# Expert pieces on ScalarE's queue, a stationary gate, groups of 5 and 3 batches, and a combine dealt by pairs

## The chip, the core and the metric

The kernel runs on one core of a Trainium2 chip. TensorE (PE) multiplies matrices, VectorE (DVE), ScalarE (ACT) and GpSimd (POOL) work on rows, and SyncE (SP) issues most of the transfers. Each engine works through its own list in order; semaphores tie the lists together. The metric is the device time of one execution in microseconds, lower is better; three runs of the kernel before took 975.7 to 980.3 us, median 976.93 us.

## The reference, cut to what matters

One decoder layer over 8 batches of 224 rows of width 512, in float32: self attention with a Gaussian prior, cross attention over a context, and a mixture of eight experts of which each row uses the best two. Each part ends in a residual sum and a layer norm.

```
x = layernorm(x + self_attention(x))              # 16 heads of 32
x = layernorm(x + cross_attention(x, ctx))        # causal
logits = x @ Wg.T + bg                            # 8 experts
vals, idx = top_k(logits, 2);  w = softmax(vals)
all_out = einsum('nd,ehd->neh', x, We) + be       # every expert
out = sum(all_out[idx] * w)                       # two per row
x = layernorm(x + out)
```

## The kernel before, in words

**Steps.** A batch's self attention is one step and its cross attention another: steps 0 to 7 are self, 8 to 15 cross. A step has 16 slots, one for each head, and each engine's list is written slot by slot. In slot n DVE adds the bias and takes the maximum of head n (`dve_bias_max`), ACT takes its exponential, POOL scales it, and PE turns the probabilities three slots later. In the same slots PE runs pieces of the output of two steps back and of the projections of the next step (`fill_slots`). Every product is made of three passes over a high and a low part (`three_passes`), each pass a matmul in fp32r. SP stacks queries and keys of each half of the heads with 12 small transfers (`stack_unit`), and loads sources, residuals and masks.

**Expert pieces.** The weights of expert 0 are split into a high and a low part late in the layer. Those of experts 1 to 7 are split ahead, in pieces of a quarter expert: a load into a stage, the high part on ACT (L878), the low part on DVE or POOL (L884), and a store of both parts to DRAM. Steps 1 to 5 split experts 3 to 7 and steps 11 and 12 experts 1 and 2, four pieces a step (`split_of`). All loads (`load_split`) and stores stand in SP's list: loads of pieces 0 and 1 behind the second stack of the step, those of 2 and 3 behind the stores of 0 and 1. ACT takes the pieces ahead of heads 4, 5, 11 and 12; DVE and POOL follow in slots 6, 7, 13 and 14.

**Gate and places.** In steps 11 to 15 the finished cross rows are turned (`pe_turn_rows`), and `pe_logits` multiplies them with the gate: the rows are stationary (112 columns loaded), the gate moves (8 columns), 24 matmuls for a batch. `dve_gate` then finds the two best experts in six links. A group of batches is placed together: `pe_rank` counts, `dve_place` gives each pair of row and expert its place (16 links), `row_hot` and `tokens` are one-hot tables, and `pe_index` multiplies them into the list of rows of each tile. Group 0 has 6 batches and 28 tiles of 128 rows, group 1 has 2 batches and 14 tiles (`GATE_TILES`, `MOE_TILES`). Batch 5 is gated and group 0 placed inside step 15, in slots 11 to 17 of DVE's list. POOL makes the 24 `row_hot` planes of group 0 after its last head, one instruction for each.

**Experts.** For each of the 42 tiles j: POOL gathers 128 rows from DRAM (`gather`, four tiles ahead), PE turns them (L1527), ACT and DVE make the high and the low part (`hi`, L1583; `lo`, L1674), PE multiplies them with the tile's expert (12 matmuls of 512 columns), DVE adds the bias (`add_bias`, L1689), and POOL scatters the rows to DRAM (L1635). PE's first product waits for experts 0 to 5.

**Combine.** From tile 32 on, one 112-row tile of the output is combined beside each expert tile: DVE adds the two weighted results to the residual and measures the row (`combine`, L1711 to L1715), POOL works out scale and shift in four small instructions (`rstd_of`, L1649 to L1654), ACT applies them (`normalise`, L1593), SP stores the tile. In iteration j the lists read:

```
DVE   lo(j+1)  combine(j-32)  add_bias(j)
POOL  gather(j+4)  scatter(j)  rstd_of(j-33)
ACT   hi(j+1)  normalise(j-33)
```

The six tiles that are left come after the loop. SP loads their results four at a time; the last four (12 to 15) are of group 1 and wait for the last scatter.

Of the kernel before, what the change touches and what calls it, by code (L numbers as in the profile page):

```python
# [30 lines left out]
H, HD = 16, 32  # L31
# [8 lines left out]
FIRST = 6  # L40
# [6 lines left out]
COMBINE_AT = MOE_AT[1] + 4  # L47
# [16 lines left out]
              "rows": {("y", 0): 0, ("y", 1): 0, ("c", 0): 1, ("c", 1): 1, ("x", 0): 2, ("x", 1): 2, ("l", 0): 9}}  # L64
OUT_SLOTS = {False: (2, 5), True: (3, 6)}
ATT_SLOT = {False: (3, 5), True: (5, 7)}
GATE_SLOT = 10
GATE_OPS = 6
PLACE_LINKS = 14
PLACE_AT = {14: (0, 4), 15: (4, 9), 16: (9, 13), 17: (13, 16)}  # L70
# [39 lines left out]
SPLIT_HI, SPLIT_LO = {4: 0, 5: 1, 11: 2, 12: 3}, {6: 0, 7: 1, 13: 2, 14: 3}  # L110

def fill_pieces(nxt, with_output, with_rows=False):
    pieces = []
    if nxt:
        for what in ("y",) * with_rows + (("c", "x") if nxt == "cross" else ("x",)):
            pieces += [(what, f, 0, 4 * T) for f in range(2)]
        if with_rows:
            pieces += [("l", 0, 0, S)]
# [20 lines left out]
def fill_slots(nxt, with_output, with_rows):  # L140
# [7 lines left out]
    for what, f, m, cost in pieces:  # L148
        if what in ("y", "c", "x", "l"):
# [11 lines left out]
def last_fill_slots():  # L161
# [3 lines left out]
    for what, n, fs in (("y", 0, (0, 1)), ("o", 1, (0, 1)), ("o", 2, (2, 3)), ("l", 7, (0,)), ("Y", 9, (0, 1)),  # L165
                        ("L", 10, (0,)), ("O", 10, (0, 1)), ("O", 11, (2, 3)), ("r", 13, (0,))):
# [33 lines left out]
def decoder_layer(nc, a, out):  # L200
    with ExitStack() as ctx:
# [33 lines left out]
        gate_w = sb("gate_w", [P, 2, KC, NE], F32R)  # L235
# [55 lines left out]
        def behind(floats, *tensors):  # L291
# [16 lines left out]
            3 * SLOT, ("x2_early", [P, 2, KC, S], F32R), ("late_stage", [P, 2, 2, D], F32R), ("tables_f", [T, 2, T], F32))  # L308
        early_stage, gate_raw = behind(5 * SLOT + 2 * KC * S + NT * D, ("early_stage", [P, 2, 2, D], F32R), ("gate_raw", [P, KC, NE], F32))
# [15 lines left out]
        x2_late, *late_places = behind(BLOCK, ("x2_late", [P, 2, KC, S], F32R), *place_tensors(1))  # L325
# [7 lines left out]
        def x2t(b):  # L333

            return x2_early if b < FIRST else x2_late

# [36 lines left out]
        experts_in, last_in = sem("experts_in"), {e: sem(f"expert_in{e}") for e in (6, 7)}  # L373
# [7 lines left out]
        row_hot_ready, tokens_step = sem("row_hot_ready"), sem("tokens_step")  # L381
# [111 lines left out]
        def rows_bank(b, f):  # L493

            return (proj_bank if b < FIRST else score_bank)[f]

        def pe_turn_rows(pe, b, f):
# [6 lines left out]
            elif b == 5:  # L504
                pe.wait_ge(rows_added, 2 * (B + 5) + f + 1)
            elif b == 6:
# [10 lines left out]
        def logits_bank(b):  # L517

            return value_bank[1] if b < FIRST else proj_bank[0]

        def pe_logits(pe, b):
# [5 lines left out]
            if b < FIRST - 1:  # L527
                pe.wait_ge(att_lo, 2 * (b + ROWS_BEHIND))
            elif b == FIRST:
                pe.wait_ge(rows_added, 2 * STEPS)  # L530
            for t in range(NT):
                last = run(three_passes(logits_bank(b)[0:T, t * NE:t * NE + NE], lambda hl, c: x2t(b)[:, hl, c, t * T:t * T + T],
                                        lambda hl, c: gate_w[:, hl, c, :]))
            last.then_inc(logits_full, 1)

        def rank_spot(g):
# [4 lines left out]
            return bank[0:T, NT * NE:(NT + tiles) * NE], bank[0:T, (NT + tiles) * NE:(NT + tiles + 1) * NE]  # L541

        def pe_rank(pe, g):
# [6 lines left out]
            pe.wait_ge(chosen_ready, hi // NT)  # L550
            nc.tensor.matmul(ranks, before[:, :], chosen[:, lo * NE:hi * NE], start=True, stop=False)
# [9 lines left out]
        def pe_index(pe, g):  # L561
# [3 lines left out]
            pe.wait_ge(row_hot_ready, g + 1)  # L565
            pe.wait_ge(tokens_step, 3 * g + 3)
# [122 lines left out]
        def pe_piece(pe, i, kinds, piece):  # L689
# [9 lines left out]
            elif what == "o":  # L699
                pe_output_piece(pe, i - 2, before2, f, m, (x_lo, i * 2 + 3) if nxt else (y_lo, 2 * (FIRST - 2) + 1))  # L700
            elif what == "O":
                pe_output_piece(pe, i - 1, before, f, m, (y_lo, 2 * (FIRST - 1) + 1))
            elif what in ("y", "Y"):
                pe_turn_rows(pe, i - ROWS_BEHIND + (what == "Y"), f)
            elif what in ("l", "L"):
                pe_logits(pe, i - ROWS_BEHIND + (what == "L"))
            elif what == "r":
                pe_rank(pe, 0)

        def pe_step(pe, i, kinds):  # L710
            before2, before, kind, nxt = kinds
            pieces, _ = schedule(i, nxt, before2)
            for n in range(H if nxt else DRAIN):
# [18 lines left out]
                if n == H + 1:  # L732
                    pe_last_output(pe, 0)

# [126 lines left out]
        def split_of(i):  # L861

            if not isinstance(i, int):
                return i - 1, i + 2, 0
            if 1 <= i <= 5:
                return i - 1, i + 2, 0
            if i in (B + 3, B + 4):
                return i - B + 2, i - B - 2, 1
            return None  # L870

        def is_self(i):
            return not isinstance(i, int) or i < B

        def act_split_expert(act, i, c):
            u, _, n = split_of(i)
            act.wait_ge(split_in[c % 2], u * 32 + c // 2 * 16 + 16)
            nc.scalar.activation(stages[n][:, c % 2, 0, :], raw_stages[n][:, c % 2, 1, :], ACT.Copy).then_inc(split_hi, 1)  # L878

        def split_expert_lo(eng, i, c, which):  # L880
            u, _, n = split_of(i)
            eng.wait_ge(split_hi, u * 4 + c + 1)
            e = nc.vector if which == "dve" else nc.gpsimd
            e.tensor_tensor(stages[n][:, c % 2, 1, :], raw_stages[n][:, c % 2, 1, :], stages[n][:, c % 2, 0, :],  # L884
                            ALU.subtract).then_inc(split_lo[which], 1)

        def load_split(sp, i, c):
            u, e, n = split_of(i)
            if c >= 2 or not (isinstance(i, int) and u == 0):
                sp.wait_ge(split_out[c % 2], u * 32 + c // 2 * 16)  # L890
            src = a["experts"][bass.ds(e, 1), :, c, :].rearrange("a p d -> p (a d)")
            sp.dma_start(raw_stages[n][:, c % 2, 1, :], src).then_inc(split_in[c % 2], 16)

        def store_split(sp, i, c):
            u, e, n = split_of(i)
            sp.wait_ge(split_lo[("dve", "pool")[c % 2]], u * 2 + c // 2 + 1)
            dst = split_dram[bass.ds(e - 1, 1), :, :, c, :].rearrange("a p h d -> p (a h) d")
            sp.dma_start(dst, stages[n][:, c % 2, :, :].bitcast(F32)).then_inc(split_out[c % 2], 16)
# [12 lines left out]
        def fill_done(eng, i, nxt, what, f, is_act):  # L911
# [7 lines left out]
            elif what in ("y", "Y"):  # L919
                rows_split(eng, i - ROWS_BEHIND + (what == "Y"), f, is_act)  # L920

# [13 lines left out]
        def act_step(act, i, kinds):  # L935
            before2, before, kind, nxt = kinds
            _, end = schedule(i, nxt, before2)
            for n in range(H if nxt else DRAIN):
                for m in HI_AT.get((i, n), []) if isinstance(i, int) else []:
                    act_weight_hi(act, m)  # L940
                if split_of(i) and n in SPLIT_HI:
# [112 lines left out]
        def dve_gate(dve, b, k):  # L1054
# [5 lines left out]
            if k == 0:  # L1060
                dve.wait_ge(logits_full, b + 1)
                nc.vector.tensor_tensor(
                    logits[:, :, :], logits_bank(b)[0:T, 0:NT * NE].rearrange("p (t e) -> p t e", e=NE),
# [91 lines left out]
        def dve_row_hot(dve, g):  # L1155
            pairs = 2 * (GATE_TILES[g][1] - GATE_TILES[g][0])
            dve.wait_ge(place_step, g * PLACE_LINKS + 13)
            nc.vector.tensor_tensor(row_hot[g][:, :, :], iota[0:T, :].rearrange("p (a b) -> p a b", a=1).broadcast_to((T, pairs, P)),
                                    each(row_f[g][:, 0:pairs], pairs, P), ALU.is_equal).then_inc(row_hot_ready, 1)
# [31 lines left out]
        def dve_step(dve, i, kinds):  # L1191
            before2, before, kind, nxt = kinds
            _, end = schedule(i, nxt, before2)
            for n in range(H if nxt else DRAIN):
# [5 lines left out]
                if split_of(i) and n in SPLIT_LO and SPLIT_LO[n] % 2 == 0:  # L1200
# [31 lines left out]
                if isinstance(i, int) and i == B + 2 and n < 4:  # L1232
                    dve_tables(dve, n)
                if rows_turned_in(i):
                    if nxt:
                        dve_gate(dve, i - ROWS_BEHIND, n - GATE_SLOT)
                if not nxt:
                    for b, first in ((FIRST - 2, 8), (FIRST - 1, 11)):
                        for k in (2 * (n - first), 2 * (n - first) + 1):
                            dve_gate(dve, b, k)  # L1240
                    for k in range(*PLACE_AT.get(n, (0, 0))):
                        dve_place(dve, 0, k)
                    if n == H + 2:
                        dve_tokens(dve, 0)
# [662 lines left out]
```

## Time and profile before

| what | us |
|---|---|
| median of three runs | 976.93 |
| the profiled execution | 980.41 |
| its span | 978.4 |
| PE busy in the span | 820.9 (84%) |
| DVE, ACT, POOL busy | 580.7, 473.2, 465.0 |

### The profile page before, as it was taken

To read this page: it belongs to the slowest core of one execution; us is meant where nothing else is said; L and a number is where in the kernel's file an instruction comes from. 1 tells how busy PE (TensorE), PEld (TensorE's weight loads), DVE (VectorE), ACT (ScalarE), POOL (GpSimd) and SP (SyncE) were. 2 spreads that over 40 slices of the span, in tenths; PEclk is the share of its full clock that TensorE was granted. 3 is DMA by queue.
4 is the path that set the end of the run, shared out by engine and by line. 5 is a ranking of instruction groups with operands and counts; after the bars stand their busy time and mean duration, and the time that the engine had idled before them with its cause. 6 is when DMAs were issued, how large, how long until landed. Compare 5 with 4: busy or idle time off the path is not lost. (4 is left out here: it accounts for less than half of the span.)

```text
span 978.4 us, 19659 instructions
## 1 busy us (share of the span) xinstructions
PE 820.9 (84%) x5920; PEld 685.6 (70%) x5920; DVE 580.7 (59%) x2250; ACT 473.2 (48%) x1502; POOL 465.0 (48%) x687
## 2 busy tenths in 40 slices
PE   4789889899989999999979799999954999996630
PEld 4668668777778788877868687887833888874420
DVE  4356566656567677777656658676362464454353
ACT  4466656566576675766645555656421111111121
POOL 0173636445364553655626264553365355544343
PEclk9798999999999999999989989999676999997765
DMA  6675556565766566576365755436935544474445
GB/s 191 155 184 132 176 147 184 163 188 173 205 176 173 131 187 164 138 178 196 88 176 163 185 150 154 120 89 192 385 149 225 172 162 162 162 234 133 156 153 139
DMA packets 83225, 166.08 MB, mean 170 GB/s; under 512 B 14592, under 2 KB 39520, under 8 KB 81984
## 3 DMA queue, kind: packets, MB, share of 16 engines
q1 hardware_dynamic: 76416, 142.95, 51.3%
q0 software_dynamic: 6720, 22.03, 6.6%
q8 instruction: 45, 0.74, 0.3%
q14 instruction: 44, 0.36, 0.1%
HBM read 75.24 MB, written 36.70 MB: 114 GB/s over the span
## 5 line engine op out<-in xcount | busy, mean ns | idle before, releaser
L838 ACT ACTIVATE probs<-probs,neg_max 112x224 f32<-112x224 f32 (+1 forms) x512 | 228.8, 450 | 70.4 <-DVE neg_max L984 69.2
L1258 POOL TENSOR_TENSOR probs<-probs,recip 112x448 f32<-112x448 f32 x128 | 119.1, 934 | 186.1 <-DVE recip L1006 186.1
L1255 POOL TENSOR_TENSOR probs<-probs,recip 112x112 f32<-112x112 f32 (+1 forms) x256 | 114.9, 472 | 168.8 <-DVE recip L1006 168.8
L984 DVE CUSTOM_DVE_ANT_0 probs<-score_bank,late_bias 112x224 f32<-112x224 f32 (+1 forms) x384 | 126.2, 366 | 99.1 <-PE turn_bank L638 97.8
L456 PE MATMUL proj_bank<-src_x,weights 128*128 128x224 f32 x1152 | 161.0, 292 | 10.5 <-DVE weights L817 4.2
L456 PEld LDWEIGHTS proj_bank<-src_x,weights 128*128 128x128 f32 x1152 | 147.1, 205 | 14.7 <-issue 10.6
L638 PE MATMUL turn_bank<-ident,probs 112*112 112x112 f32 x896 | 134.8, 268 | 21.8 <-ACT probs_t L850 13.4
L638 PEld LDWEIGHTS turn_bank<-ident,probs 112*112 112x112 f32 x896 | 96.2, 137 | 27.4 <-issue 8.7
L626 PE MATMUL score_bank<-stack 96*112 96x224 f32 (+1 forms) x512 | 101.5, 281 | 9.0 <-DVE neg_max L984 6.4
L456 PE MATMUL proj_bank<-weights,attended 128*112 128x512 f32 x384 | 105.0, 416 | 3.0 <-DVE src_x L745 2.0
L852 DVE COPY probs_t<-turn_bank 112x448 f32<-112x448 f32 (+1 forms) x192 | 107.3, 559 | 0.0
L626 PEld LDWEIGHTS score_bank<-stack 96*112 96x112 f32 x512 | 83.7, 184 | 23.3 <-DVE neg_max L984 7.2
L838 ACT ACTIVATION_READ_ACCUMULATOR probs<-probs,neg_max 112x1 f32 x512 | 97.2, 190 | 0.0
L456 PEld LDWEIGHTS proj_bank<-weights,attended 128*112 128x112 f32 x384 | 66.7, 182 | 29.3 <-issue 7.5
L456 PE MATMUL value_bank<-experts,xt_odd 128*128 x252 | 73.1, 446 | 15.1 <-DVE xt_odd L1674 15.0
L1635 POOL DMA_INDIRECT y_rows<-y_out,to_row x42 | 42.4, 1009 | 88.7 <-DVE y_out L1689 88.7
L456 PE MATMUL value_bank<-experts,xt_even 128*128 x252 | 72.4, 443 | 8.3 <-DVE xt_even L1674 7.7
L456 PEld LDWEIGHTS value_bank<-experts,xt_odd 128*128 128x128 f32 x252 | 52.3, 215 | 27.7 <-issue 16.5
L456 PEld LDWEIGHTS value_bank<-experts,xt_even 128*128 128x128 f32 x252 | 52.5, 215 | 21.1 <-issue 9.7
L456 PE MATMUL proj_bank<-weights,src_x 128*112 128x512 f32 x192 | 57.5, 428 | 8.4 <-DVE qk L746 8.4
L1689 DVE TENSOR_TENSOR y_out<-value_bank,be_rows 128x512 f32<-128x512 f32 x42 | 29.0, 691 | 54.0 <-PE value_bank L456 47.5
L456 PE MATMUL proj_bank<-src_c,weights 128*128 128x224 f32 x384 | 54.5, 295 | 5.9 <-DVE rows L1016 5.9
(160 smaller groups left out, 1310.1 us busy)
## 6 DMA issues: line engine op xcount, KB each, us to landing
stack<-qk SPq DMA_DIRECT2D x384, 112.0 KB, 2.2
experts<-split_experts SPq DMA_DIRECT2D x7, 2048.0 KB, 13.5
split_experts<-early_stage SPq DMA_DIRECT2D x20, 512.0 KB, 3.7
values<-values_next SPq DMA_DIRECT2D x32, 224.0 KB, 4.6
x_rows<-rows SPq DMA_DIRECT2D x16, 448.0 KB, 3.6
comb_y<-y_rows SPq DMA_DIRECT2D x16, 448.0 KB, 6.0
raw_early_stage<-in_experts SPq DMA_DIRECT2D x20, 256.0 KB, 4.3
split_experts<-late_stage SPq DMA_DIRECT2D x8, 512.0 KB, 3.8
```

The lines of the kernel that those rows point to most:

```text
L456: last = nc.tensor.matmul(ps, lhs, rhs, start=first, stop=end)
L626: last = nc.tensor.matmul(score_bank[n % 2][0:T, qt * S:qt * S + w], st[:, j, 0, o + qt * T:o + qt * T + T], st[:, j, 1, o:o + w], start=T ...
L638: last = nc.tensor.transpose(turn_bank[n % 2][0:T, o:o + T], probs[:, n % P_RING, qt, kt * T:kt * T + T], ident[0:T, 0:T])
L838: last = nc.scalar.activation(probs[:, r, qt, 0:w], probs[:, r, qt, 0:w], ACT.Exp, bias=neg_max[:, r, qt:qt + 1], scale=-1.0, accum_out=ro ...
L852: nc.vector.tensor_copy(probs_t[:, n % T_RING, 0:w], turn_bank[n % 2][0:T, 0:w]).then_inc(copied_dve, 1)
L984: last = nc.vector.tensor_tensor_reduce(probs[:, r, qt, 0:w], score_bank[n % 2][0:T, qt * S:qt * S + w], bias[:, qt, 0:w], -SCALE, -MASKED ...
L1255: last = nc.gpsimd.tensor_tensor(probs[:, r, qt, 0:w], probs[:, r, qt, 0:w], recip[:, r, qt:qt + 1].broadcast_to((T, w)), ALU.mult)
L1258: last = nc.gpsimd.tensor_tensor(probs[:, r], probs[:, r], recip[:, r, :].rearrange("p (a b) -> p a b", b=1).broadcast_to((T, NT, S)), ALU ...
L1635: nc.gpsimd.indirect_dma_start(y_dram[:, :], bass.IndirectOffsetOnAxis(ap=to_row[:, j:j + 1], axis=0), y_out[:, j % Y_RING, :], None).then ...
L1689: nc.vector.tensor_tensor(y_out[:, j % Y_RING, :], value_bank[j % 2][:, :], be_rows[:, bass.ds(e, 1), :].rearrange("p a d -> p (a d)"), AL ...
```

## The change

Constants: `FIRST` goes from 6 to 5 (the groups become 5 and 3 batches, 25 and 18 tiles, 43 in all); `EARLY = 6` keeps what `FIRST` meant for banks and buffers. `MOE_AT`, `place_tensors` and the rest follow.

**Expert pieces.** Loads move from SP's list to ACT's, two or three slots ahead of use; each waits, on ACT, until the stage's last store has landed. The low parts come one slot later. Experts 1 and 2 are spread over steps 11 to 14, two pieces each.

```diff
-SPLIT_HI, SPLIT_LO = {4: 0, 5: 1, 11: 2, 12: 3}, {6: 0, 7: 1, 13: 2, 14: 3}
+SPLIT_IN, SPLIT_HI, SPLIT_LO = {2: 0, 3: 1, 10: 2, 11: 3}, {6: 0, 7: 1, 13: 2, 14: 3}, {7: 0, 8: 1, 14: 2, 15: 3}
...
+        def act_load_split(act, i, c):
+            done, e, first, _, zone = split_of(i)
+            if c >= 2 or not (isinstance(i, int) and i == 1):
+                act.wait_ge(split_out[c % 2], (done + c // 2) * 16)
...
+            act.dma_start(raw_stages[zone][:, c % 2, 1, :], src).then_inc(split_in[c % 2], 16)
...
-            if split_of(i):
-                load_split(sp, i, 0)
-                load_split(sp, i, 1)
...
-                for c in range(2, 4):
-                    load_split(sp, i, c)
```

**Gate.** The gate's high and low part are stationary together (16 columns) and a batch's 224 rows move: 8 matmuls. ACT copies the 16 x 224 result to SBUF (`act_logits`), and two small matmuls with a constant add the two halves and turn the result back (`pe_fold`), one or two slots later.

```diff
+            for n in range(2 * KC):
+                last = nc.tensor.matmul(logits_bank(b)[0:2 * NE, 0:S], gate_w[:, n // 2, :, :].rearrange("p h e -> p (h e)"),
+                                        x2t(b)[:, n % 2, n // 2, :], start=n == 0, stop=n == 2 * KC - 1)
...
+            for t in range(NT):
+                last = nc.tensor.matmul(logits_bank(b)[0:T, S + t * NE:S + t * NE + NE], logits_t(b)[:, t * T:t * T + T],
+                                        fold[:, :], start=True, stop=True)
```

**Places in the last step.** With batch 4 the last of group 0, its logits move from slot 7 to slot 4, the count to slot 10, the place links from slots 14 to 17 to slots 11 to 14. POOL makes 8 of 20 `row_hot` planes, DVE the other 12 in one instruction in slot 15, `tokens` in slot 16; `pe_index` and `dve_index` move from the expert part into slots 18 and 19. Batch 5 is gated in slots 13 to 18 for group 1. SP's load of expert 3, and the residual, bias and store behind it in SP's list, wait for batch 5's folded logits (slot 14) instead of its logits (slot 10).

```diff
-PLACE_AT = {14: (0, 4), 15: (4, 9), 16: (9, 13), 17: (13, 16)}
+PLACE_AT = {11: (0, 4), 12: (4, 8), 13: (8, 12), 14: (12, 16)}
+POOL_HOTS = 8
...
+                    if n == H - 1:
+                        dve_row_hot(dve, 0)
+                        for k in range(2):
+                            dve_gate(dve, EARLY - 1, k)
+                    if n == H:
+                        dve_tokens(dve, 0)
...
+                if n == H + 2:
+                    pe_index(pe, 0)
```

**Experts and combine.** The first product waits for its own expert only; each expert is announced by itself. Tile 0 is turned ahead of batch 6's rows. Group 1's gate, count, places and index stand one or two tiles later. Output tiles are combined beside two of every three expert tiles from tile 28 on, scale and shift are made for two tiles at once, and both are normalised one iteration later, behind `hi` of the following tile. SP loads the results of tiles 14 and 15 between the last stores.

```diff
-COMBINE_AT = MOE_AT[1] + 4
+COMBINE_AT = MOE_AT[1] + 3
+COMBINED = {COMBINE_AT + 3 * t // 2: t for t in range(GATE_TILES[0][1])}
...
-                if COMBINE_AT <= j:
-                    combine(j - COMBINE_AT)
+                if j in COMBINED:
+                    combine(COMBINED[j])
...
-                if COMBINE_AT < j:
-                    rstd_of(j - COMBINE_AT - 1)
+                if COMBINED.get(j, 0) % NT:
+                    rstd_of(COMBINED[j] // NT)
...
-                if COMBINE_AT < j:
-                    normalise(j - COMBINE_AT - 1)
+                if j - 1 in COMBINED and COMBINED[j - 1] % NT:
+                    normalise(COMBINED[j - 1] // NT)
```

## Rows read from the trace of the kernel before

**Rows 1.** Stretches: us; PE, PEld, DVE, ACT, POOL busy; PEclk; DMA; GB/s.

```profile
81.90:295.60 213.70, 190.64 (x1539) 158.92 (x1538) 136.80 (x565) 136.02 (x449) 103.73 (x111) 0.97 0.64 180
295.60:332.90 37.30, 37.08 (x315) 31.20 (x314) 26.49 (x113) 25.41 (x87) 18.54 (x21) 1.00 0.53 138
489.00:588.20 99.20, 87.09 (x674) 75.16 (x673) 60.38 (x281) 51.61 (x177) 45.73 (x82) 0.90 0.62 170
588.20:670.40 82.20, 79.19 (x674) 68.45 (x674) 59.65 (x277) 47.77 (x170) 39.67 (x78) 0.98 0.47 121
```

**Rows 2.** The same view: row_hot; tiles 0 to 27; tiles 32 to 41.

```profile
722.60:738.10 15.50, 4.11 (x30) 2.76 (x29) 3.52 (x5) 2.51 (x4) 15.50 (x26) 0.72 0.31 116
755.70:855.40 99.70, 99.39 (x521) 82.26 (x521) 48.08 (x119) 19.01 (x34) 53.34 (x56) 0.97 0.49 163
869.50:945.40 75.90, 50.46 (x156) 38.19 (x156) 36.28 (x60) 11.08 (x17) 26.26 (x48) 0.73 0.47 149
```

**Rows 3.** Chain that ended last: start, us, what.

```profile
689.77 18.91 DMA x_rows<-rows
...
743.38 10.77 DMA rows_x<-x_rows,from_row
...
852.41 2.78 PE value_bank L456 x12
...
855.63 2.79 PE value_bank L456 x12
...
945.42 1.33 POOL y_rows L1635
...
954.70 5.04 DMA comb_y<-y_rows
```

**Rows 4.** Waits, whole run: us in total, times, longest.

```profile
ACT early_stage L878 <- DMA raw_early_stage<-in_experts: 34.1, 15, 6.8
ACT late_stage L878 <- DMA raw_late_stage<-in_experts: 14.3, 4, 6.9
```

**Rows 5.** Timeline, step 4 into 5: start, us, engine, line, [idle before].

```profile
251.95 0.94 POOL L1258 TENSOR_TENSOR probs<-probs,recip 112x448 f32<-112x448 f32 x1 [1.90 <-DVE recip L1006]
...
253.57 7.81 SPq L1363 DMA_DIRECT2D stack<-qk  x12
...
261.68 0.89 SPq L892 DMA_DIRECT2D raw_early_stage<-in_experts  x2
...
265.97 0.63 ACT L878 ACTIVATE early_stage<-raw_early_stage 128x512 fp32r<-128x512 f32 x1 [6.30 <-DMA raw_early_stage<-in_experts]
```

**Rows 6.** DMA issues: count, KB each, median us to landing.

```profile
split_experts<-early_stage SPq DMA_DIRECT2D x20, 512.0 KB, 3.7
...
y_rows<-y_out,to_row POOLq DMA_INDIRECT x42, 2.7
```

**Rows 7.** Timeline: a batch's logits in step 14; projections.

```profile
650.81 2.50 PE L456 MATMUL value_bank<-gate_w,x_early 128*112 128x8 f32 x24
...
666.85 2.25 PE L456 MATMUL proj_bank<-src_x,weights 128*128 128x224 f32 x18
```

**Rows 8.** Line 1158: ns min/median/max.

```profile
L1158 DVE TENSOR_TENSOR row_hot<-iota,row_f x1: 1215/1215/1215, 801.8 to 801.8; 112x1024 bf16<-112x1024 f32 x1
```

**Rows 9.** Timeline: one tile with a combine, from lo to lo.

```profile
884.69 0.69 DVE L1674 TENSOR_TENSOR xt_odd<-turn_bank,xt_odd 128x512 fp32r<-128x512 f32 x1 [4.17 <-ACT xt_odd L1583]
...
888.44 0.69 DVE L1689 TENSOR_TENSOR y_out<-value_bank,be_rows 128x512 f32<-128x512 f32 x1 [0.67 <-issue]
...
889.41 1.02 POOL L1635 DMA_INDIRECT y_rows<-y_out,to_row  x1 [4.85 <-DVE y_out L1689]
...
892.02 0.81 ACT L1593 ACTIVATE comb_x<-comb_x,m_shift,m_rstd 112x512 f32<-112x512 f32 x1 [7.36 <-POOL m_shift L1654]
...
892.74 0.58 ACT L1583 ACTIVATE xt_even<-turn_bank 128x512 fp32r<-128x512 f32 x1
...
893.34 0.69 DVE L1674 TENSOR_TENSOR xt_even<-turn_bank,xt_even 128x512 fp32r<-128x512 f32 x1 [4.21 <-ACT xt_even L1583]
```

More of the change, by code:

```diff
@@ new lines, in split_of, with split_chunk @@
+            return None
+        def split_chunk(i, n, table):
+            if not split_of(i):
+                return None
+            c = table.get(n)
+            return c if c is not None and c < split_of(i)[3] else None
+        def act_load_split(act, i, c):
+            done, e, first, _, zone = split_of(i)
+            if c >= 2 or not (isinstance(i, int) and i == 1):
+                act.wait_ge(split_out[c % 2], (done + c // 2) * 16)
+            if isinstance(i, int) and i == B + 3:
+                act.wait_ge(o_full, 2 * B)
+            src = a["experts"][bass.ds(e, 1), :, first + c, :].rearrange("a p d -> p (a d)")
+            act.dma_start(raw_stages[zone][:, c % 2, 1, :], src).then_inc(split_in[c % 2], 16)
@@ L885, in split_expert_lo @@
                             ALU.subtract).then_inc(split_lo[which], 1)
[L887 to L892, printed above, removed]
         def store_split(sp, i, c):
[L895 to L898, printed above, removed]
+            done, e, first, _, zone = split_of(i)
@@ L920, in fill_done @@
                 rows_split(eng, i - ROWS_BEHIND + (what == "Y"), f, is_act)
+            elif what in ("l", "L") and is_act:
+                act_logits(eng, i - ROWS_BEHIND + (what == "L"))
         def act_keep_sum(act, n):
@@ L940, in act_step @@
                     act_weight_hi(act, m)
-                if split_of(i) and n in SPLIT_HI:
+                if split_chunk(i, n, SPLIT_IN) is not None:
+                    act_load_split(act, i, SPLIT_IN[n])
+                if split_chunk(i, n, SPLIT_HI) is not None:
                     act_split_expert(act, i, SPLIT_HI[n])
@@ L1515, in pe_last_output @@
         def pe_last_output(pe, half):
+            if half == 0:
+                pe.wait_ge(logits_added, EARLY)
             for h in (2 * half, 2 * half + 1):
@@ L1589, in pair_weights, with normalise @@
                 nc.scalar.activation(pair_w[:, 1, tiles], pair_w[:, 0, tiles], ACT.Exp).then_inc(pair_exp, 1)
[L1591 to L1594 removed]
+            def normalise(b):
+                act.wait_ge(m_step, 4 * b + 4)
+                for t in range(NT * b, NT * b + NT):
+                    nc.scalar.activation(comb_x[:, t % CX_RING, :], comb_x[:, t % CX_RING, :], ACT.Identity,
+                                         bias=m_shift[:, t:t + 1], scale=m_rstd[:, t:t + 1]).then_inc(m_normed, 1)
+            hi(0)
             for f in range(2):
                 rows_split(act, 6, f, True)
[L1598 removed]
             for j in range(MT):
@@ L1727, in dve_experts @@
                     lo(j + 1)
-                for b, first in ((6, 1), (7, 4)):
+                for b, first in ((6, 2), (7, 5)):
                     if first <= j < first + 3:
```

241 lines of the change are left out of this document (140 added, 101 removed).

## The prediction, made before the change was run

> **What bounds the kernel now.** I read the busy time by stretch first. It shows two kernels in one. Up to 670 us PE is the bound: step 6, which splits no expert piece, takes 37.3 us and PE works 37.08 of them; steps 13 and 14 take 82.2 us with 79.19 of PE [rows 1]. The steps that do split pieces are longer: steps 1 to 5 take 213.7 us, 42.7 each, with PE idle for 23 us, and steps 11 and 12 take 99.2 us, 17.0 more than steps 13 and 14, which do the same without the pieces [rows 1]. After that the kernel is bound by chains. Where group 0's row_hot planes are made, PE works 4.11 of 15.5 us and POOL all of it; tiles 0 to 27 go at PE's rate, 99.39 of 99.7 us; tiles 32 to 41, which carry a combine, have PE at work for 50.46 of 75.9 us at a granted clock of 0.73 [rows 2]. Then I read the chain that ended last from the end back: it gives the spacing of two products without a combine, 855.63 - 852.41 = 3.22 us, and the last scatter at 945.42, after which the span runs on for 978.4 - 945.42 = 33.0 us [rows 3]. The list of waits names what holds the piece steps: ACT stood still 34.1 and 14.3 us for pieces that had not landed, up to 6.9 us at a time [rows 4]. The timeline shows why: SP issues 12 stack transfers from 253.57 for 7.81 us, only then the two loads at 261.68, and ACT gets its piece at 265.97 after 6.30 us of idling [rows 5].
>
> **The change part by part.** The sum is made on the profiled execution, 980.4 us, which lies 3.5 above the median of 976.9.
>
> *Pieces in steps 1 to 5.* The load leaves SP's list, so the stand of some 6 us ahead of head 4 goes. Late next: the load waits on ACT until the stage is free. Piece 3's low part now stands behind the last head's scaling on POOL (251.95 + 0.94 [rows 5]); with 1.3 us for itself and 0.5 of issue the store leaves at about 254.7 and lands 3.7 later [rows 6], at 258.4. ACT is at that slot near 257, four heads of exponentials into the step: a wait of 1.4 us. In slot 11 the same for piece 1, whose low part now follows slot 8's scaling and the four row operations there: about 3.5 us. Four issues of 0.89/2 = 0.44 [rows 5] make 1.8 us on ACT. Behind these waits stand ACT's exponentials, and DVE, POOL and PE wait for those, as they do now. The new stands add to 6.7 us a step against 34.1/5 = 6.8 now [rows 4], but in three bits: PE is three heads behind ACT, so a stand of 1.4 us reaches it hardly and one of 6 us mostly. Ends: nothing gained, or all of 42.7 - 37.3 = 5.4 a step, 27. I take 2 us a step, **10 us**, less than half of PE's idle time.
>
> *One rule against this edit.* The row shows a load that is short to issue (0.44 us) and late because of what stands ahead of it in its list [rows 5]. The Trainium skill (DMA: Bandwidth & Descriptors, Issuing engines are not separate DMA queues) says that transfers from several engines share the same 16 DMA engines and that a second issuing engine saves only the issue time. By that rule alone the 28 loads would save SP 28 x 0.44 = 12 us that bind nothing, and the time would stay as in rival A.
>
> *Pieces in steps 11 to 14.* Two a step, loaded in slots 2 and 3 into a stage whose stores landed a step ago, and used four slots (10 us) later: no stand. The two long steps fall to the length of 13 and 14, -17.0 [rows 1]; the two others take on the pieces, +1 each.
> The logits go from 24 matmuls in 2.50 us to 8 of 224 columns at 2.25/18 = 0.125 each [rows 7] and two small ones, 1.2 us: -1.3 in each of four PE-bound steps. ACT's copy lies between two slots, covered by the heads; uncovered it costs 0.5. Sum -17.0 + 2 - 1.3 x 4 = -20.2; ends -8 (one of the two long steps stays) and -22. I take **-19**.
>
> *Places.* POOL makes 8 planes instead of 24. The 24 take 15.5 us [rows 2], 0.64 each: -10.2. Against it, DVE makes 12 planes ahead of the last head's reciprocal: 1.215 x 12/8 = 1.8 us [rows 8] on which POOL's last scaling and its planes wait. So -8.4 at the index, and the gather behind it. That the links come three slots earlier gives nothing by itself: in slot 12 DVE still waits for the store that lands 18.91 us after 689.77, at 708.7 [rows 3], since four expert loads are ahead of it. Expert 3's load and what follows it on SP go out some 15 us later, and are wanted past 770. The first gathers still share the DMA with expert 6, as the one of 10.77 us does [rows 3]. Ends -2 and -12; **-8**. The product of tile 0 no longer waits for experts 0 to 5, which had landed anyway: 0. Two sets of logits beside tiles 0 to 3: **-2.4**. The other moves in the expert part (turns, group 1's tables, one or two tiles later) lie under PE's 3.22 us a tile: 0, or +2 where DVE's 12 planes in one tile show.
>
> *Combine by pairs.* With a combine beside every tile the lists form a ring [rows 9]: lo starts at 884.69; combine and add_bias end at 889.13 (4.44); the scatter follows 0.28 later at 889.41; scatter, scale and shift until ACT starts at 892.02 (2.61); one normalise until hi at 892.74 (0.72); hi until lo at 893.34 (0.60). Sum 8.65 a tile. In the new lists the ring closes once in three tiles, since normalise of a pair stands ahead of the hi two tiles on: 2 x 4.44 + 0.28 + 2.61 + 0.15 (two columns) + 2 x 0.72 + 0.60 = 13.96 for three tiles, 4.65 a tile. The plain tile's lo and add_bias (2 us) fit into the 3 us in which POOL works. PE needs 3 x 3.22 = 9.7 of it at full clock.
> From product 28 on: 0.9 us to the first lo, 2 for gathers slowed by the loads of results (estimate), four rings of 55.8, and 11.9 into the fifth to the last scatter: 70.7 us for 15 tiles, one more than before. Then the tail: the scatter lands after 2.7 [rows 6], the results 0.4 + 5.0 later [rows 3]; five combines of 2.4 end at 20.1; the sixth tile's load goes out behind the first pair's store at 16.5 and lands at 21, so its combine ends at 23.4; scale, two normalises and the issue 3.7; from there to the span's end 6.3, as now. 33.4 against 33.0. Together 104.1 against 978.4 - 855.4 = 123.0: **-18.9**. Ends: -22 (no delay at the start) and +8 (rival B).
>
> Sum -10 - 19 - 8 - 2.4 - 18.9 = -58.3: 980.4 becomes 922.1, and on the scale of the median 3.5 less, **918 us**.
>
> **The rivals.**
> A, the stands only move: ACT waits for stores as long as it did for loads. For it: my own count of the stands, 6.7 against 6.8 us a step. Against it: their pieces are shorter than PE's lead. Steps 1 to 5 give nothing, 11 to 14 half: 918 + 10 + 10 = 938 us.
> B, PE becomes the bound in the combine tiles. In tiles 32 to 41 a tile costs PE 50.46/10 = 5.05 us at 0.73 [rows 2], 15.1 for three, already over 13.96; at the low level (1.2 GHz) it is 6.44, or 19.3 for three: five rings cost 27 us more, 945. Against it: a ring has one gap of some 3 us, and after it three tiles in a row, the last of which should run at the full level.
> C, the piece steps come down to the steps without pieces: 17 more in steps 1 to 5, 3 in 11 to 14: 898 us. For it: PE's work in steps 1 to 5 is 190.64/5 = 38.1 each [rows 1].
> D, slower: the stores of pieces go out on SP's list among its stacks, and a transfer that stands behind others there can take 18.91 us to land [rows 3]. In steps 1 to 5 ACT waits for ten of them. If each lands after 15 us instead of 3.7, less 2 of PE's lead, that is 10 x 9.3 = 93 us: 1,011 us. It decides over the gains from a landing of about 11.5 us on (6 us a wait). Against it: the median of 20 such stores is 3.7 [rows 6].
> E, the places gain nothing, because PE's last attention work (output of step 15, expert loads) sets the first product: 918 + 8 = 926, inside the forecast's own range.
>
> **How the numbers follow.** Forecast 0.62 (own range 905 to 930, E in it), A 0.12, B 0.10, C 0.13, D 0.03. The range of 900 to 944 holds the forecast, A, half of C and a part of B: 8 in 10. Only D is slower; a change of under 0.5% (5 us, about what a measurement of this kernel can tell from none) would need A and B together with no gain at the places: 0.02. Faster 0.95, the same 0.02, slower 0.03.
>
> **What would show it.** After the change: ACT's waits at L878's successor near zero, and new waits of 1 to 4 us ahead of ACT's own loads; steps 11 to 14 of about 40 us each; row_hot on POOL some 5 us and the first gather about 8 us sooner after step 15's start; two lo of a ring 4.4 us apart and every third about 5; a granted clock over 0.8 in the combine tiles; a tail of 33 us. Wrong would make it: steps 1 to 5 over 42 us, a ring over 16 us, or stores of pieces that take over 10 us to land.

## The result, and the profile after

| | before | after |
|---|---|---|
| median, us (range, runs) | 978.6 (975.7 to 982.3, 4) | 921.0 (920.1 to 925.5, 4) |
| profiled execution, its span | 980.4, 978.4 | 921.0, 918.8 |

The ratio is 0.9419 (95%: 0.9372 to 0.9465). The fourth run of the kernel before, 982.3 us, moves its median from 976.9 to 978.6. Forecast: 918 us, 900 to 944. The sum came out right, but in part by luck: of its five terms one failed (steps 1 to 5, 10.5 us short), two made up for it by giving 9.7 us more than forecast (steps 11 to 14 and the places), and one came true for another cause than the one named (the combine).

The busy time by stretch of the changed kernel: steps 1 to 5, step 6, steps 11 and 12, steps 13 and 14 (as [rows 1]), then row_hot on POOL, products 0 to 27, and most of the stretch with combines (as [rows 2]). Columns as there.

```profile
79.50:293.70 214.20, 192.25 (x1551) 161.57 (x1550) 137.62 (x571) 136.57 (x452) 104.00 (x112) 0.94 0.65 177
293.70:329.80 36.10, 35.87 (x302) 29.97 (x301) 25.26 (x107) 24.50 (x85) 18.52 (x21) 1.00 0.60 156
485.60:564.40 78.80, 75.81 (x649) 64.94 (x649) 58.72 (x279) 50.59 (x176) 42.03 (x80) 1.00 0.70 176
564.40:643.20 78.80, 75.81 (x649) 64.94 (x649) 58.52 (x279) 50.61 (x176) 42.06 (x80) 1.00 0.63 165
696.30:701.10 4.80, 1.94 (x9) 1.28 (x8) 0.44 (x4) 1.97 (x3) 4.80 (x10) 0.86 0.96 366
715.60:814.00 98.40, 97.48 (x505) 79.89 (x506) 51.82 (x127) 19.54 (x36) 54.92 (x58) 0.97 0.57 182
819.40:881.40 62.00, 49.54 (x217) 37.27 (x216) 37.68 (x63) 13.17 (x21) 30.83 (x39) 0.97 0.63 203
```

By the starts of steps and products the spans compare so:

| stretch | before | after | change | forecast |
|---|---|---|---|---|
| up to step 1 | 81.9 | 79.5 | -2.4 | 0 |
| steps 1 to 5 | 213.7 | 214.2 | +0.5 | -10 |
| steps 6 to 10 | 193.4 | 191.9 | -1.5 | 0 |
| steps 11 to 14 | 181.4 | 157.6 | -23.8 | -19 |
| step 15 to product 0 | 85.3 | 72.4 | -12.9 | -8 |
| products 0 to 27 | 99.7 | 98.4 | -1.3 | -2.4 |
| product 28 to the end | 123.0 | 104.8 | -18.2 | -18.9 |

Steps 11 to 14 became equal and nearly all TensorE's, 75.81 of 78.8 us. Before the change steps 13 and 14 differed in the granted clock; their rows, and that of step 11 after it:

```profile
588.20:630.10 41.90, 40.40 (x337) 34.86 (x337) 29.80 (x139) 23.87 (x86) 19.86 (x39) 0.96 0.50 131
630.10:670.40 40.30, 38.79 (x338) 33.58 (x338) 29.84 (x139) 23.90 (x86) 19.81 (x39) 1.00 0.43 110
485.60:525.00 39.40, 37.90 (x325) 32.47 (x325) 29.34 (x140) 25.32 (x89) 21.01 (x40) 1.00 0.70 176
```

Steps 1 to 5 did not move, though ScalarE's waits for pieces that have not landed [rows 4] are gone. The list of waits of the same five steps shows what came instead, first ScalarE's, then TensorE's (us in total, times, longest).

```profile
ACT probs L883 <- DMA split_experts<-early_stage: 18.3, 6, 3.9
...
PE turn_bank L679 <- ACT probs_t L895: 15.7, 5, 3.7
```

ScalarE stands ahead of its own loads (by the diff four and three slots ahead of their copies), for the store that frees the stage, and five of these stands, one a step, reach TensorE. The timeline of step 4 shows one (start, us, engine and line, in brackets the idle time before it and what ended it).

```profile
228.44 0.23 POOL L1339 TENSOR_SCALAR var_eps<-mean_var 112x2 f32<-112x2 f32 x1
...
229.99 1.30 POOL L940 TENSOR_TENSOR early_stage<-raw_early_stage,early_stage 128x512 fp32r<-128x512 f32 x1
...
231.47 0.61 SPq L947 DMA_DIRECT2D split_experts<-early_stage  x1
232.41 4.57 SPq L1428 DMA_DIRECT2D stack<-qk  x7
...
234.88 0.34 ACTq L929 DMA_DIRECT2D raw_early_stage<-in_experts  x1
235.34 0.48 ACT L883 ACTIVATE probs<-probs,neg_max 112x224 f32<-112x224 f32 x1 [3.19 <-DMA split_experts<-early_stage]
...
236.86 0.44 PE L679 MATMUL turn_bank<-ident,probs 112*112 112x112 f32 x1 [3.39 <-ACT probs_t L895]
```

POOL does four small row operations (from 228.44) before piece 1's low part at 229.99; SP's store of it therefore leaves at 231.47; ScalarE's load in slot 11 waits until it has landed; behind the load stand the exponentials, 3.19 us, and TensorE idles 3.39 us. What that costs further is in the busy time by stretch right before, in and after the stand:

```profile
226.00:233.40 7.40, 7.40 (x46) 5.89 (x42) 4.69 (x23) 4.28 (x13) 5.65 (x7) 1.00 0.20 69
233.40:236.80 3.40, 0.07 (x1) 0.00 (x0) 0.17 (x1) 1.46 (x6) 2.17 (x4) 0.88 0.89 243
236.80:240.00 3.20, 3.14 (x21) 1.69 (x22) 1.32 (x6) 0.94 (x5) 1.25 (x2) 0.50 0.91 246
240.00:243.00 3.00, 3.00 (x17) 3.00 (x16) 1.40 (x6) 2.76 (x8) 0.47 (x1) 0.54 0.89 239
243.00:246.00 3.00, 3.00 (x30) 3.00 (x30) 1.31 (x7) 1.26 (x6) 1.32 (x2) 1.00 0.73 264
```

After 3.4 us without work TensorE has a granted clock of 0.50 and 0.54, the 1.2 GHz level, for 6.2 us, in which it loses about half: 3.4 + 3 us in this step. The Trainium skill (TensorE: Matmul & The Clock Gate, Why this matters for your kernels) names idle gaps between bursts of matmuls as what drops the clock; these rows agree.

Step 4 is the dearest of its kind. Steps 2 to 5, each with one stand of 3.2 to 3.7 us on TensorE, read:

```profile
123.90:166.10 42.20, 38.97 (x318) 33.05 (x317) 27.94 (x115) 27.74 (x93) 21.28 (x24) 0.96 0.65 185
166.10:209.00 42.90, 39.09 (x318) 32.33 (x317) 28.26 (x116) 27.96 (x93) 21.55 (x24) 0.96 0.68 183
209.00:252.20 43.20, 39.72 (x313) 33.05 (x313) 27.70 (x115) 27.29 (x91) 20.99 (x24) 0.92 0.68 178
252.20:293.70 41.50, 38.03 (x309) 31.45 (x309) 27.12 (x114) 26.91 (x89) 20.49 (x24) 0.96 0.66 186
```

What the granted clock lacks of 1.00 comes to 1.7, 1.7, 3.5 and 1.7 us (an estimate, length times what is lacking): some 2 us a stand on the mean, behind 3.4 us of idling.

In the chain that ended last, the places and the end (as [rows 3]):

```profile
662.58 18.23 DMA x_rows<-rows
...
704.87 7.78 DMA rows_x<-x_rows,from_row
...
884.25 4.22 DMA y_rows<-y_out,to_row
888.49 4.95 DMA comb_y<-y_rows
902.83 4.20 DMA comb_y<-y_rows
```

The gather shown is tile 0's, which lands after 7.8 us (8.7 before); tile 1's, which product 0 stands behind in TensorE's list, lands after 7.7 us and not 10.77 [rows 3]. From the last scatter at 884.25 the span runs on for 34.6 us (33.0 before, 33.4 forecast).

The ring of the combine tiles, in the timeline (as [rows 9], but for three tiles):

```profile
844.01 0.69 DVE L1748 TENSOR_TENSOR xt_odd<-turn_bank,xt_odd 128x512 fp32r<-128x512 f32 x1 [3.83 <-ACT xt_odd L1653]
...
853.52 0.99 POOL L1710 DMA_INDIRECT y_rows<-y_out,to_row  x1 [1.73 <-DVE y_out L1763]
854.59 0.23 POOL L1723 TENSOR_SCALAR m_var<-m_mean_var 112x2 f32<-112x2 f32 x1
...
856.24 1.52 ACT L1664 ACTIVATE comb_x<-comb_x,m_shift,m_rstd 112x512 f32<-112x512 f32 x2 [6.83 <-POOL m_shift L1728]
...
858.27 0.69 DVE L1748 TENSOR_TENSOR xt_even<-turn_bank,xt_even 128x512 fp32r<-128x512 f32 x1 [3.84 <-ACT xt_even L1653]
```

From lo to lo three tiles take 858.27 - 844.01 = 14.26 us (forecast 13.96). So far the forecast's picture holds; run e5 shows what it hid.

### The profile page after: what moved, and what is told of

The parts are those of the page before. It is cut to its first block and busy times, and to the rows that moved or that the text cites. A ratio compares the mean times of both kernels' runs of the same rounds, so it can differ in the third digit from the quotient of the medians.

```text
span 918.8 us, 19491 instructions
## 1 busy us (share of the span) xinstructions
PE 785.6 (86%) x5840; PEld 653.0 (71%) x5840; DVE 579.7 (63%) x2254; ACT 475.0 (52%) x1511; POOL 449.2 (49%) x641
## 5 line engine op out<-in xcount | busy, mean ns | idle before, releaser
L466 PE MATMUL proj_bank<-src_x,weights 128*128 128x224 f32 x1152 | 155.8, 287 | 7.0 <-DVE weights L862 3.9
L466 PEld LDWEIGHTS proj_bank<-src_x,weights 128*128 128x128 f32 x1152 | 143.5, 201 | 10.2 <-issue 6.3
L466 PE MATMUL value_bank<-experts,xt_even 128*128 x264 | 68.7, 410 | 4.2 <-DVE xt_even L1748 3.6
L466 PE MATMUL value_bank<-experts,xt_odd 128*128 x252 | 64.7, 406 | 4.5 <-DVE xt_odd L1748 3.1
L466 PEld LDWEIGHTS value_bank<-experts,xt_even 128*128 128x128 f32 x264 | 49.7, 194 | 16.0 <-issue 6.1
L705 PE MATMUL value_bank<-probs_t,values 112*32 112x224 f32 (+1 forms) x1024 | 60.9, 359 | 0.0
L466 PEld LDWEIGHTS value_bank<-experts,xt_odd 128*128 128x128 f32 x252 | 47.0, 193 | 15.2 <-issue 6.1
```

The source lines that it names most:

```text
L466: last = nc.tensor.matmul(ps, lhs, rhs, start=first, stop=end)
L705: last = nc.tensor.matmul(value_bank[unit][HD * j:HD * j + HD, c * S + q0:c * S + S], values[:, kt, n * HD:n * HD + HD], probs_t[:, n % T_ ...
```

## The experiments

Each edit is made on the changed kernel (921.0 us) unless it says otherwise; a time is the median of 4 runs. The kernel before, run beside them, took 976 to 977 in the median.

**Why steps 1 to 5 gained nothing.** Theory S: the one stand in slot 11. Theory W: the pieces' work and traffic.

*e1: copies and low parts of pieces 0 and 1 a slot sooner.* The low parts are then back in slots 6 and 7, where the kernel before had them.

```diff
-SPLIT_IN, SPLIT_HI, SPLIT_LO = {2: 0, 3: 1, 10: 2, 11: 3}, {6: 0, 7: 1, 13: 2, 14: 3}, {7: 0, 8: 1, 14: 2, 15: 3}
+SPLIT_IN, SPLIT_HI, SPLIT_LO = {2: 0, 3: 1, 10: 2, 11: 3}, {5: 0, 6: 1, 13: 2, 14: 3}, {6: 0, 7: 1, 14: 2, 15: 3}
```

> The changed kernel with one edit: the first two pieces of a step are copied in slots 5 and 6 and their low parts made in slots 6 and 7, one slot sooner, so that POOL makes piece 1's low part ahead of its four row operations of slot 8 and not behind them. Theory S (the stand of 3.2 us on ScalarE in slot 11, which waits for piece 1's store, holds steps 1 to 5, and TensorE pays 3.2 to 3.7 us of idling and then a lower clock for it): the stand goes, steps 1 to 5 fall from 214 us by 3.2 x 5 = 16 to 5.2 x 5 = 26 us, so 895 to 905 us against 921 of the changed kernel. Theory W (the pieces' own work and traffic, 0.59 to 0.68 of the DMA engines, make these steps long, in whatever order): within 4 us of 921.

898.7 us (896.6 to 903.0): S. Its steps 1 to 5 by the busy time by stretch, and TensorE's wait for ScalarE in them by the list of waits:

```profile
77.10:270.60 193.50, 183.91 (x1551) 155.31 (x1549) 137.91 (x571) 136.81 (x452) 103.78 (x111) 0.98 0.73 196
```

```profile
PE turn_bank L679 <- ACT probs_t L895: 1.6, 5, 0.6
```

20.7 us less for the same pieces, at a higher DMA share (0.73 against 0.65), TensorE's work 8.3 us shorter at the higher clock. All of it lies in steps 2 to 5 (169.8 us in the changed kernel, 149.1 here: 5.2 a step); step 1 takes 44.4 us in both.

*e2: no pieces in steps 1 to 5.* Experts 3 to 7 are read from the two experts that are split; their own weights are left out.

```diff
-            if not isinstance(i, int) or 1 <= i <= 5:
-                return (i - 1) * 2, i + 2, 0, 4, 0
+            if not isinstance(i, int):
+                return None
...
-            sp.dma_start(experts[:, e, :, :, :].bitcast(F32), split_dram[e - 1])
+            sp.dma_start(experts[:, e, :, :, :].bitcast(F32), split_dram[(e - 1) % 2])
```

> The changed kernel without the twenty pieces of steps 1 to 5 (no load, copy, low part or store); experts 3 to 7 are read from the two split experts of steps 11 to 14 instead, so the expert part works on other weights in the same amounts. It is the floor for these steps. By both theories they come down to the length of steps 6 and 8, 36 to 37.4 us each: 180 to 188 us in place of 214, so 887 to 895 us. Under S run e1 comes close to this floor (within 10 us); under W e1 stays some 30 us above it. If even this run stays over 910 us, neither the pieces nor their stands made steps 1 to 5 long.

893.8 us. Steps 1 to 5 take 187.7 us. Without any piece the kernel is only 4.9 us faster than e1; W would have left e1 some 30 us above it. All the excess of e1 lies in step 1, 44.4 us against 38.6.

*e3: the loads of steps 1 to 5 back on SP's list.*

```diff
                 load_weights(sp, i)
+            if on_sp(i):
+                for c in range(2):
+                    sp_load_split(sp, i, c)
...
                 for c in range(2):
                     store_split(sp, i, c)
+                if on_sp(i):
+                    for c in range(2, 4):
+                        sp_load_split(sp, i, c)
```

> The changed kernel with the loads of steps 1 to 5 issued from SP's list at the places that they had before (the first two behind the stack transfers, the other two behind the stores of the first two), the slots of copies, low parts and stores as in the changed kernel. The forecast's step (the queue takes away 10 us of stands): 931 us. Theory S: the wait for the store of piece 1 moves from ScalarE to SP, where 12 stack transfers stand behind it for 3 us; ScalarE no longer stands in slot 11, and the copies come two slots later than in the kernel before, so the loads are in time: 905 to 918 us. Theory W: within 4 us of 921.

929.2 us, 8.2 slower: near the forecast's 10, and against my own S, which had it faster. S had named the stack transfers behind SP's new wait and counted their delay as covered. It is not; in the list of waits of these steps TensorE waits for them:

```profile
PE score_bank L667 <- DMA stack<-qk: 21.5, 5, 5.0
```

These steps take 221.0 us here. So the +0.5 us of the change is made of two parts that cancel: with the loads on SP, the later copies and low parts make the steps 7.3 us longer than in the kernel before, and the move to ScalarE's list takes 6.8 us off again.

*e4: the loads of steps 11 to 14 on SP's list*, where `on_sp` now holds for these steps.

```diff
                 load_weights(sp, i)
+            if on_sp(i):
+                for c in range(2):
+                    sp_load_split(sp, i, c)
```

> The changed kernel with the loads of steps 11 to 14 issued from SP's list behind the stack transfers, as before, still two pieces a step over four steps and copied in slots 6 and 7. If spreading the pieces and using them two slots later made the 24 us in these steps: within 2 us of 921. If ScalarE's queue made a part of it: 1 to 2 us of stand in each of four steps, 925 to 929 us.

920.9 us, no change, and the four steps take 157.6 us in both. There the stage has been free for a whole step and nothing waits. So the queue is worth 8 us where a load waits for a store and nothing where it does not; the 23.8 us of steps 11 to 14 come from the spreading, the later use and the logits. Whether the queue is worth anything in steps 1 to 5 once the low parts stand a slot sooner, no run shows.

**The other terms.**

*e6: 19 planes on POOL.*

```diff
-POOL_HOTS = 8
+POOL_HOTS = 19
```

> The changed kernel with 19 of group 0's 20 row_hot planes made on POOL and one on VectorE, instead of 8 and 12. If the planes lie on the path to the first gather and product, as the forecast has it: 11 x 0.64 = 7.0 us more on POOL, 11 x 0.10 = 1.1 less on VectorE, 927 us. Rival E (the last attention work and the expert loads set the first product): within 1.5 us of 921.

924.9 us: +3.9 of the expected 5.9, with ranges that touch (924.0 to 926.6, and 920.1 to 925.5). The stretch itself tells it better; from step 15 to product 0 it takes 78.2 us and not 72.4:

```profile
642.60:720.80 78.20, 49.48 (x330) 37.78 (x329) 36.70 (x168) 29.10 (x99) 38.87 (x66) 0.75 0.74 261
```

That is 5.8 us of the expected 5.9: the planes are on the path, and rival E is out.

*e7: the logits matmuls three times.*

```diff
-            for n in range(2 * KC):
+            for n in list(range(2 * KC)) * 3:
```

> The changed kernel with each set of eight logits matmuls done three times into the same bank (sixteen more a set, 1.7 to 2.0 us of TensorE, eight sets). If TensorE bounds steps 11 to 14 and tiles 0 to 4, as the forecast's logits terms assume: six of the eight sets count, 6 x 1.85 = 11 us, 932 us. If these steps still have slack on TensorE: under 925 us.

930.8 us (924.2 to 935.8, a wide range). In its profile steps 11 to 14 take 164.2 us in place of 157.6, TensorE's work 158.18 in place of 151.62: 1.65 us a step, all of which counts. These steps are TensorE's. The profile is of the fastest of the four executions. Beside the tiles the added work counts less: two sets, some 3.3 us, made products 0 to 27 take 99.3 us in place of 98.4.

**Where the 18 us beside the combines come from.**

*e5: one combine a tile, as before the change; rstd and normalise work on one tile.*

```diff
-COMBINED = {COMBINE_AT + 3 * t // 2: t for t in range(GATE_TILES[0][1])}
+COMBINED = {COMBINE_AT + 1 + t: t for t in range(GATE_TILES[0][1])}
...
-                if j - 1 in COMBINED and COMBINED[j - 1] % NT:
-                    normalise(COMBINED[j - 1] // NT)
+                if j - 1 in COMBINED:
+                    normalise(COMBINED[j - 1])
...
-                if COMBINED.get(j, 0) % NT:
-                    rstd_of(COMBINED[j] // NT)
+                if j in COMBINED:
+                    rstd_of(COMBINED[j])
```

> The changed kernel with the combine dealt as before: one tile of the result beside each of tiles 29 to 38, with one rstd chain and one normalise a tile, instead of two beside every three tiles. Ring theory (combine, scatter, rstd, normalise, hi and lo close a ring wherever a normalise stands ahead of the next hi; the kernel before took 75.9 us for ten such tiles): product 28 to the last scatter becomes 3.2 + 75.9 + 4 x 3.2 = 92 us in place of some 69, so 941 us against 921. Rival (the gain beside the combines came from the higher clock and from group sizes, not from the dealing): within 5 us of 921.

910.0 us: 11 us faster where my theory had 20 slower, and outside its rival too. The ring that the forecast feared, in the timeline:

```profile
836.44 0.69 DVE L1747 TENSOR_TENSOR xt_odd<-turn_bank,xt_odd 128x512 fp32r<-128x512 f32 x1
836.69 1.01 POOL L1709 DMA_INDIRECT y_rows<-y_out,to_row  x1 [0.39 <-DVE y_out L1762]
...
837.78 0.25 POOL L1722 TENSOR_SCALAR m_var<-m_mean_var 112x1 f32<-112x1 f32 x1
...
839.61 0.81 ACT L1663 ACTIVATE comb_x<-comb_x,m_shift,m_rstd 112x512 f32<-112x512 f32 x1 [3.21 <-POOL m_shift L1727]
...
840.94 0.69 DVE L1747 TENSOR_TENSOR xt_even<-turn_bank,xt_even 128x512 fp32r<-128x512 f32 x1
```

A tile takes 840.94 - 836.44 = 4.50 us, against 8.65 in [rows 9], with the same instructions. The difference is a place in POOL's list. The kernel before did a result's rstd chain one tile later, `rstd_of(j - COMBINE_AT - 1)`: behind the next tile's scatter, which waits for the next tile's combine. In the changed kernel, and here, it stands in the tile of its own combine, and POOL works on it while VectorE combines the next. POOL's own list now sets the pace: the chain that ended last runs along it (scatter, four small instructions, gather) for ten tiles, and it works 35.42 of the 43.4 us:

```profile
827.50:870.90 43.40, 37.70 (x166) 28.30 (x165) 34.31 (x56) 11.84 (x19) 35.42 (x60) 0.96 0.80 244
```

Against the changed kernel, product 28 to the last scatter takes some 64 us in place of 70, and what follows it 30.3 in place of 34.6.

*e10: e5 with rstd one tile later.*

```diff
-                if j in COMBINED:
-                    rstd_of(COMBINED[j])
+                if j - 1 in COMBINED:
+                    rstd_of(COMBINED[j - 1])
```

> Run e5 (one combine a tile) with one edit: POOL does the rstd chain of a tile of the result one tile later in its list, behind the next tile's scatter, as the kernel before had it. Theory P (the place of rstd in POOL's list made the old ring of 8.65 us, since rstd then waits for the next tile's combine, add_bias and scatter; with rstd in the same tile the ring is 4.49 us, and the pairs had no part in it): nine or ten rings longer by 4.16, 37 to 42 us, 945 to 952 us against 910. Rival (the old ring was long because of the low clock of TensorE or the gathers beside it): within 10 us of 910.

948.1 us, +38.1 by that edit alone. The old ring is back, in the timeline:

```profile
850.70 0.69 DVE L1747 TENSOR_TENSOR xt_even<-turn_bank,xt_even 128x512 fp32r<-128x512 f32 x1 [4.18 <-ACT xt_even L1653]
...
855.42 1.01 POOL L1709 DMA_INDIRECT y_rows<-y_out,to_row  x1 [4.83 <-DVE y_out L1762]
856.50 0.25 POOL L1722 TENSOR_SCALAR m_var<-m_mean_var 112x1 f32<-112x1 f32 x1
...
857.99 0.81 ACT L1663 ACTIVATE comb_x<-comb_x,m_shift,m_rstd 112x512 f32<-112x512 f32 x1 [7.33 <-POOL m_shift L1727]
...
859.32 0.69 DVE L1747 TENSOR_TENSOR xt_odd<-turn_bank,xt_odd 128x512 fp32r<-128x512 f32 x1 [4.18 <-ACT xt_odd L1653]
```

8.62 us from lo to lo. VectorE waits 4.18 us a tile for what it had itself held up. So the place of rstd is worth 38 us here, and dealing by pairs loses 11 against one a tile with rstd in that place. Pairs with rstd late were not run, so whether pairs alone would have shortened the old ring is open.

*e8: the pair's normalise a tile later.*

```diff
-                if j - 1 in COMBINED and COMBINED[j - 1] % NT:
-                    normalise(COMBINED[j - 1] // NT)
+                if j - 2 in COMBINED and COMBINED[j - 2] % NT:
+                    normalise(COMBINED[j - 2] // NT)
...
```

> The changed kernel with the normalise of a pair one tile later in ScalarE's list, so that it stands behind the next hi and its input is ready when it is reached. Ring theory: the ring of 14 us per three tiles is closed by ScalarE standing for rstd ahead of hi; without that stand three tiles take what VectorE needs for them (two combines at 2.4, three lo and three add_bias, about 11 us) or TensorE's 9.7: 3 us less in each of four rings, 909 us against 921. The last pair's normalise falls into the tail, as it does now or 1 us later. Rival: VectorE's own list or the gathers take the ring's place at 13 to 14 us, and it is within 3 us of 921; and if the stores and loads of results come too late, 2 to 5 us slower.

915.2 us: -5.8, half of what the ring theory gave (product 28 to the end takes 99.9 us in place of 104.8). The chain that ended last names what took the ring's place, gathers that stand behind POOL's other work and land after some 8 us; no run tests that reading:

```profile
843.05 7.87 DMA rows_x<-x_rows,from_row
...
858.95 7.94 DMA rows_x<-x_rows,from_row
```

**Versions that beat both.** *e9* puts the edits of e1 and e5 together.

```diff
+SPLIT_IN, SPLIT_HI, SPLIT_LO = {2: 0, 3: 1, 10: 2, 11: 3}, {5: 0, 6: 1, 13: 2, 14: 3}, {6: 0, 7: 1, 14: 2, 15: 3}
...
+COMBINED = {COMBINE_AT + 1 + t: t for t in range(GATE_TILES[0][1])}
```

> The two edits that gained, together: low parts one slot sooner (run e1, 898.7 us) and the combine dealt one tile at a time (run e5, 910.0 against 921.0). They lie in different parts of the kernel, so the gains should add: 898.7 - 11 = 888 us. If the place of the rings hangs on the clock or the transfers of the steps ahead of it: 892 to 899.

891.7 us (885.1 to 893.1): the gains add but for some 4 us, which is within the spread of these runs. In the profile both parts are there in full: steps 1 to 5 take 193.6 us, product 28 to the end 95.2.

*e11* adds two edits to e9:

```diff
+FIRST_STEP = {0: 0, 1: 1, 10: 2, 11: 3}, {3: 0, 4: 1, 13: 2, 14: 3}, {4: 0, 5: 1, 14: 2, 15: 3}
...
+            if isinstance(i, int) and i == 1:
+                table = FIRST_STEP[(SPLIT_IN, SPLIT_HI, SPLIT_LO).index(table)]
...
-COMBINED = {COMBINE_AT + 1 + t: t for t in range(GATE_TILES[0][1])}
+COMBINED = {COMBINE_AT + 3 + t: t for t in range(GATE_TILES[0][1])}
```

> Run e9 with two small edits: in step 1 alone the first two pieces are loaded in slots 0 and 1 and copied in 3 and 4, so that SP's stores of them lie ahead of the stack transfers of step 2 (step 1 took 44.4 us in run e1 and 38.6 without pieces in run e2); and the first combine stands beside tile 31 and not 29, so that two plain tiles cover the landing of the last scatters and the first loads of results (VectorE stood 5.4 us there in run e5). Expected: 4 us from step 1, 2 us from the start, 882 us, if e9 is at 888. If step 1 is long for its own stack transfers (7.0 us of stand on ScalarE in e1, 5.4 in e2), the first gives nothing: 886.

881.6 us (881.1 to 887.8), ratio to the kernel before 0.9055 (0.9005 to 0.9104). Its first step by the busy time by stretch:

```profile
75.40:111.60 36.20, 34.40 (x303) 29.98 (x302) 26.46 (x115) 26.96 (x92) 19.66 (x19) 0.95 0.66 185
```

36.2 us against 44.4 in e9: the pieces now cost these steps nothing (185.9 us for five, 187.7 in e2 without pieces). Why step 1 is even shorter than in e2 is open: ScalarE waits 4.1 us there for a stack transfer, 5.4 in e2 and 7.0 in e1. And of the 10.3 us between the profiles of e9 and e11, 5.1 lie ahead of step 1, where only one load differs. The later start gave nothing: from the scatter of tile 28 to the end e9 takes 90.9 us and e11 92.1. From that scatter to the next one it takes 7.4 us in both, though in e11 no combine stands there any more; I had read it as the first combine's wait for results, and what makes it is open.

## Why the prediction was right, and where not

- *Steps 1 to 5, -10 forecast, +0.5 measured.* The step that failed is "PE is three heads behind ACT, so a stand of 1.4 us reaches it hardly": the other stand, of "about 3.5 us" in slot 11, was foreseen in place and size (3.19 measured) and then counted as mostly covered. It reached TensorE nearly whole (15.7 of 16.7 us in five steps), and the stretch at 1.2 GHz behind it, some 2 us a stand, the sum did not have. The stand of 1.4 us came in one step only (1.7 us). By e3 the queue did give 6.8 us in these steps; the later copies and low parts took 7.3, where the sum had them at most in part. Rival A (the stands only move) is what happened here, e1 and e3 show by which wait. Rival C's picture is what e1 reached in steps 2 to 5 (149.1 us, as in e2); that its price of 898 us is also e1's time is chance: C had steps 1 to 5 fall by 27 us, and in e1 they fell by 20.2.
- *The rule on issuing engines.* Of steps 11 to 14 the Trainium skill (DMA: Bandwidth & Descriptors, Issuing engines are not separate DMA queues) is right: 920.9 with the loads on SP, 921.0 without. In steps 1 to 5 the queue was worth 8.2 us (e3). That all transfers share the same 16 DMA engines, as that page of the Trainium skill has it, no run here shows by itself; what an issuing engine also has is the work behind a load that must wait.
- *Steps 11 to 14, -19 forecast, -23.8 measured.* Right in kind (e4, e7), off in three sizes. The two other steps took on the pieces at no cost, where I had put +2. The measure for the two long steps, the mean of steps 13 and 14, was itself long: step 13 had a granted clock of 0.96 and took 41.9 us, step 14 at 1.00 took 40.3, and all four came below that. The logits gave less than the 1.3 charged: against step 14 TensorE's work fell from 38.79 to 37.90, 0.9 a step.
- *Places, -8 forecast, -12.9 measured.* The planes gave 10.7 (15.5 to 4.8 us; 10.2 counted). The sooner landing of tile 1's gather, 3.0 us, was not in the sum. VectorE's 12 planes took 2.1 us (1.8 charged), of which 0.9 shows: POOL begins its planes 53.1 us into step 15, and 52.2 before the change.
- *Logits beside tiles, -2.4 forecast, -1.3 measured*, within what the sum can tell; by e7 the work of a set counts there only in part.
- *Combine, -18.9 forecast, -18.2 measured.* Ring, clock (0.97) and tail came as worked out, so rival B is out. But "the ring closes once in three tiles" is not what the gain needed: with rstd in its new place one combine a tile does better still (e5). I took 8.65 us for the price of a normalise ahead of a hi; e5 and e10 show that it was the price of rstd behind the next scatter. A ring can be summed up right and still not say which of its links is too long.
- *Rival D* needed stores that land after 11.5 us; the 20 stores landed after 3.4 us in the median, and ScalarE's longest wait for one was 3.9. *Rival E* is out by e6.
- The 2.4 us up to step 1 I do not count as the change's: kernels with the same program up to there reached that point between 76.1 (e7) and 81.1 us (e5).

## What to carry to other kernels

When a load is moved to another engine's list, price what stands behind it there, up to the engine that bounds the step, and put the wait where the buffer has long been free: one slot sooner for two pieces a step was worth 22 us here, more than the queue. When a ring bounds a loop, write for each link which iteration's work it stands behind in its engine's list, and try to pull each forward by one; that moved 38 us, where regrouping the work lost 11. After a wait that reaches TensorE add the time at the lower clock to the price.

## What was not expected of the hardware

A stand of 3.4 us cost TensorE nearly as much again afterwards in step 4, 6.2 us at a granted clock of 0.50 to 0.54, and some 2 us on the mean of four steps. Without the pieces' stands the same steps ran at 0.98 with the DMA share up from 0.65 to 0.73, so the traffic had room. An instruction that only issues a load held an engine for 3.2 us by its wait, and 0.34 us by itself.
